# A vision-transformer layer with a product-key feed-forward: expert weights by half-height products, four shared PSUM banks

## What was changed

The array sided becomes scaled, without the zero halves, built by one instruction on 128 partitions. Each product takes the 64 partitions of its token's half and writes 32 columns; the two halves write to different PSUM banks. Four banks (pair_ps) serve inner and the weights in turn; the weights go in four steps of two banks with 16 tokens of each half, and one multiply takes both banks of a step.

```diff
-BANK_PAIRS = CHUNK // (2 * BLOCKS)
-BANKS = HALF // BANK_PAIRS
+BANKS = BLOCKS // 4
+STEP = CHUNK // BLOCKS
+STEPS = HALF // STEP
...
-    inner_ps = psum("inner_ps", [P, 2, CHUNK])
-    weight_ps = psum("weight_ps", [P, 2, CHUNK])
+    pair_ps = psum("pair_ps", [P, 4, CHUNK])
...
-    sided = sb("sided", [P, 2 * FAR, 2, BLOCKS, NEAR], F16)
+    scaled = sb("scaled", [P, 2 * FAR, BLOCKS, NEAR], F16)
...
         def inner(i, par):
             for k in range(BANKS):
-                pe.wait_ge(rectified, BANKS * i + k + 1)
+                if k >= 4:
+                    pe.wait_ge(rectified, BANKS * i + k - 3)
                 for n in range(4 * k, 4 * k + 4):
-                    mm = nc.tensor.matmul(inner_ps[:, k % 2, P * (n % 4):P * (n % 4 + 1)], down[:, n, :], xT[par][:],
+                    mm = nc.tensor.matmul(pair_ps[:, k % 4, P * (n % 4):P * (n % 4 + 1)], down[:, n, :], xT[par][:],
                                           start=True, stop=True)
                 mm.then_inc(inner_full, 1)
 
-        def expert_weights(i, banks):
-
-            for k in banks:
-                if k % (BANKS // 2) == 0:
-                    pe.wait_ge(built, 5 * i + 4 + k // (BANKS // 2))
-                pe.wait_ge(weighted, BANKS * i + k + 1)
-                for s in range(BANK_PAIRS):
-                    t = BANK_PAIRS * k + s
+        def expert_weights(i, steps):
+
+            for m in steps:
+                if m == 0:
+                    pe.wait_ge(rectified, BANKS * (i + 1))
+                if m % (STEPS // 2) == 0:
+                    pe.wait_ge(built, 4 * i + 3 + m // (STEPS // 2))
+                if m >= 2:
+                    pe.wait_ge(weighted, STEPS * i + m - 1)
+                for s in range(STEP):
+                    t = STEP * m + s
                     for part in range(2):
-                        mm = nc.tensor.matmul(weight_ps[:, k % 2, 2 * BLOCKS * s:2 * BLOCKS * (s + 1)],
-                                              row_hot[:, t // NEAR, :, t % NEAR],
-                                              sided[:, FAR * part + t // NEAR, :, :, t % NEAR],
-                                              start=(part == 0), stop=(part == 1))
+                        for side in range(2):
+                            rows = slice(CHOSEN * side, CHOSEN * (side + 1))
+                            mm = nc.tensor.matmul(pair_ps[:, 2 * (m % 2) + side, BLOCKS * s:BLOCKS * (s + 1)],
+                                                  row_hot[rows, t // NEAR, :, t % NEAR],
+                                                  scaled[rows, FAR * part + t // NEAR, :, t % NEAR],
+                                                  start=(part == 0), stop=(part == 1))
                 mm.then_inc(weight_full, 1)
...
         def body(i, pair, par, ahead):
-            expert_weights(i, range(2))
+            expert_weights(i, range(1))
             if ahead >= 2:
                 score_keys(i + 2, par)
-            expert_weights(i, range(2, BANKS))
+            expert_weights(i, range(1, STEPS))
...
-            for side in range(2):
-                rows = slice(CHOSEN * side, CHOSEN * (side + 1))
-                shape = [CHOSEN, 2, FAR, BLOCKS * NEAR]
...
-                nc.vector.tensor_tensor(dst, hot.rearrange("p a f (b n) -> p a f b n", n=NEAR), weight, ALU.mult)\
-                  .then_inc(built, 1)
+            shape = [P, 2, FAR, BLOCKS * NEAR]
...
+            nc.vector.tensor_tensor(scaled[:], hot.rearrange("p a f (b n) -> p a f b n", n=NEAR), weight, ALU.mult)\
+              .then_inc(built, 1)
...
-        def weigh(i, k):
-
-            dve.wait_ge(rectified, 2 + BANKS * i + BANKS)
-            dve.wait_ge(weight_full, BANKS * i + k + 1)
-            v = vals[:].rearrange("p n (s t) -> p s n t", s=2)[:, :, :, BANK_PAIRS * k:BANK_PAIRS * (k + 1)]
-            nc.vector.tensor_tensor(v, weight_ps[:, k % 2, :].rearrange("p (t s n) -> p s n t", s=2, n=BLOCKS), v,
-                                    ALU.mult).then_inc(weighted, 1)
+        def weigh(i, m):
+
+            dve.wait_ge(rectified, BANKS * (i + 1))
+            dve.wait_ge(weight_full, STEPS * i + m + 1)
+            v = vals[:].rearrange("p n (s t) -> p s n t", s=2)[:, :, :, STEP * m:STEP * (m + 1)]
+            src = pair_ps[:, 2 * (m % 2):2 * (m % 2) + 2, :].rearrange("p s (t n) -> p s n t", n=BLOCKS)
+            nc.vector.tensor_tensor(v, src, v, ALU.mult).then_inc(weighted, 1)
...
-            for k in range(BANKS):
+            for m in range(STEPS):
                 if ahead >= 1:
-                    weigh(i + 1, k)
-                if k == 1 and finish_before is not None:
+                    weigh(i + 1, m)
+                if m == 0 and finish_before is not None:
                     finish(*finish_before)
-                if ahead >= 2 and k < DECIDE:
-                    decide(i + 2, k)
+                if ahead >= 2:
+                    decide(i + 2, 2 * m)
+                    decide(i + 2, 2 * m + 1)
```

More of the change, by code:

```diff
@@ L937, in _ @@
         mm.then_inc(key_folded, 1)
-        flat = weight_ps[:].rearrange("p a b -> p (a b)")
+        flat = pair_ps[:].rearrange("p a b -> p (a b)")
         for s in range(SLOTS):
@@ L943, in _ @@
         pe.wait_ge(key_copied, 1)
-        pe.wait_ge(ffn_setup, 7)
+        pe.wait_ge(ffn_setup, 6)
         pe.wait_ge(bias_loaded, 16 * BIAS_PARTS)
@@ L992, in expert_weights @@
                 mm.then_inc(weight_full, 1)
         def up_product(i):
-            pe.wait_ge(weighted, 2 + BANKS * (i + 1))
+            pe.wait_ge(weighted, STEPS * (i + 1))
             pe.wait_ge(finished, i + 1)
@@ L1048, in copy_choices @@
         def copy_choices(j):
-            act.wait_ge(built, 5 * j)
+            act.wait_ge(built, 4 * j)
             act.wait_ge(choices_turned, j + 1)
@@ L1057, in rectify @@
                 act.wait_ge(inner_full, BANKS * i + k + 1)
-                nc.scalar.activation(vals[:, 4 * k:4 * k + 4, :].rearrange("p n t -> p (n t)"), inner_ps[:, k % 2, :],
+                nc.scalar.activation(vals[:, 4 * k:4 * k + 4, :].rearrange("p n t -> p (n t)"), pair_ps[:, k % 4, :],
                                      ACT.Relu, scale=1.0 / SCALE).then_inc(rectified, 1)
@@ L1119, in _ @@
         copy_x(1, 1, False)
-        pool.wait_ge(ffn_setup, 7)
+        pool.wait_ge(ffn_setup, 6)
         decode(0)
@@ L1135, in _ @@
     def _(dve):
-        dve.sem_inc(rectified, 2)
-        dve.sem_inc(weighted, 2)
         dve.sem_inc(finished, 1)
@@ L1151, in _ @@
         dve.wait_ge(key_folded, 2)
-        src = weight_ps[0:1, :, :].rearrange("p a b -> p (a b)")
+        src = pair_ps[0:1, 0:2, :].rearrange("p a b -> p (a b)")
         nc.vector.tensor_copy(bkey_row[:, 0, :], src).then_inc(bias_parts, 1)
@@ L1161, in _ @@
         dve.wait_ge(bias_parts, 4)
-        nc.vector.memset(sided[:], 0.0).then_inc(ffn_setup, 1)
-        dve.wait_ge(ffn_setup, 7)
+        dve.wait_ge(ffn_setup, 6)
         def search(j):
@@ L1253, in build_blocks @@
             dve.wait_ge(low_ready, j + 1)
-            dve.wait_ge(built, 5 * j + 1)
-            for side in range(2):
-                rows = slice(CHOSEN * side, CHOSEN * (side + 1))
-                shape = [CHOSEN, 2, FAR, BLOCKS * NEAR]
[L1258 to L1262, removed]
-                nc.vector.tensor_tensor(dst, hot.rearrange("p a f (b n) -> p a f b n", n=NEAR), weight, ALU.mult)\
-                  .then_inc(built, 1)
+            dve.wait_ge(built, 4 * j + 1)
+            shape = [P, 2, FAR, BLOCKS * NEAR]
+            hot = block_hot[:].rearrange("p f b n -> p f (b n)")[:, None, :, :].broadcast_to(shape)
+            weight = weight16[:].rearrange("p a (f n) -> p (a f) n", n=NEAR)
+            weight = weight[:, :, None, :].broadcast_to([P, 2 * FAR, BLOCKS, NEAR])
+            nc.vector.tensor_tensor(scaled[:], hot.rearrange("p a f (b n) -> p a f b n", n=NEAR), weight, ALU.mult)\
+              .then_inc(built, 1)
         def build_rows(half):
```

## What the kernel has to compute

```python
h = embed(x)                                   # 8 images x 1024 tokens x 128
h = layernorm(h + attention(h))                # 16 heads, causal
# feed-forward over 4096 experts, 8 heads with 8 chosen experts each:
s1, s2 = q1 . keys[:, 0], q2 . keys[:, 1]      # 64 keys a side
s1t, i1 = top_k(s1, 8); s2t, i2 = top_k(s2, 8)
scores, best = top_k(all sums s1t + s2t, 8)
indices = i1 * 64 + i2 at best
inner = x . w_down[indices]
vals = relu(inner) * softmax(scores)
h = layernorm(h + sum over chosen of vals * w_up[indices])
```

## Baseline

| what | us |
|---|---|
| time, median of 3 (lowest to highest) | 3752.89 (3752.16 to 3757.0) |
| the profiled execution's own time; its span | 3743.79; 3742.0 |
| PE, PEld, DVE, ACT, POOL busy over the span | 3087.6, 2072.9, 2885.2, 1429.9, 1330.4 |
| in 2950 to 3700 us (750 us of feed-forward): PE, PEld, DVE, ACT busy | 626.48, 562.26, 722.47, 250.29 |
| one tile: start of row_hot's first build to that of the next tile's (3010.63 to 3038.86) | 28.23 |
| in 2200 to 3700 us, PE's waits ahead of the weight products: on DVE vals; on DVE row_hot | 115.3; 109.9 |

### One profiled run, no edit

One profiled execution on the slowest core, in us unless ns is written; L12 is line 12 of the kernel. 1 busy time (PEld: TensorE's weight loads), 2 busy tenths in 40 slices (PEclk: granted clock), 3 DMA queues, 4 the chain that ended last, 5 costly groups with the idle time before them and its releaser, 6 DMA issues.

```text
span 3742.0 us, 79130 instructions
## 1 busy us (share of the span) xinstructions
PE 3087.6 (83%) x28105; PEld 2072.9 (55%) x28168; DVE 2885.2 (77%) x7872; ACT 1429.9 (38%) x2690; POOL 1330.4 (36%) x868
## 2 busy tenths in 40 slices
PE   6889888888888888888658888888888888888888
PEld 3334343343434334343247777777777777777777
DVE  3556656656665755666379999999999999999997
ACT  0444445444444544444323233233233333332332
POOL 0566646656565655656511111111111111111110
PEclk8999999999999999999879999999999999999999
DMA  2110111111011011011010000000000000000000
GB/s 55 36 36 22 34 35 31 25 37 35 19 38 36 21 35 36 24 31 36 20 36 3 2 2 3 2 2 2 3 2 2 3 2 2 2 3 2 2 3 4
DMA packets 60358, 67.84 MB, mean 18 GB/s; under 512 B 23090, under 2 KB 33231, under 8 KB 59999
## 3 DMA queue, kind: packets, MB, share of 16 engines
q1 hardware_dynamic: 60190, 65.56, 7.0%
HBM read 10.45 MB, written 4.19 MB: 4 GB/s over the span
## 4 chain that ended last, share of the span: by engine, by line
DVE 34%; issue 12%; PE 3%; DVEq 1%; ACT 0%; DMA 0%; SPq 0%; ACTq 0%
DVE ranks L1176 5%; DVE row_hot L1270 4%; DVE sided L1263 4%; DVE vals L1278 4%; DVE tops L1171 4%; DVE place L1189 2%; DVE block_hot L1251 2%; PE weight_ps L988 2%; DVE match L1194 1%; DVE best L1184 1%; DVE coded L1205 1%; DVE expert L1226 1%; DVE cand L1179 1%; DVE choice L1218 0%; PE up_ps L1000 0%
## 5 line engine op out<-in xcount | busy, mean ns | idle before, releaser
L663 DVE TENSOR_REDUCE maxima<-wide 128x1 f32<-128x768 f32 (+6 forms) x704 | 686.8, 1025 | 415.9 <-PE wide L389 413.9
L556 ACT ACTIVATE probs<-score 128x512 f32<-128x512 f32 (+3 forms) x1536 | 707.4, 490 | 697.0 <-PE score L416 370.0
L594 POOL TENSOR_TENSOR sums<-sums,probs 128x2048 f32<-128x2048 f32 (+3 forms) x256 | 776.1, 3032 | 118.1 <-ACT probs L556 94.7
L413 PE MATMUL score<-stack 98*128 98x512 f16 (+3 forms) x1536 | 506.8, 348 | 114.8 <-ACT probs L556 103.3
L988 PE MATMUL weight_ps<-sided,row_hot 128*128 128x64 f16 x8192 | 353.7, 203 | 288.1 <-DVE row_hot L1270 144.9
L1058 ACT ACTIVATE vals<-inner_ps 128x512 f32<-128x512 f32 x512 | 306.1, 598 | 669.4 <-PE inner_ps L975 669.4
L1102 POOL CAST ranksf<-ranks 128x128 f32<-128x128 uint32 x64 | 22.4, 350 | 1508.6 <-DVE ranks L1176 1508.6
L387 PE MATMUL wide<-stack 96*128 96x512 f16 (+3 forms) x1536 | 432.3, 357 | 127.1 <-DMA stack<-parts 96.9
L988 PEld LDWEIGHTS weight_ps<-sided,row_hot 128*128 128x128 f16 x8192 | 306.7, 104 | 370.1 <-DVE vals L1278 166.4
L975 PE MATMUL inner_ps<-xT,down 128*128 128x128 f32 x4096 | 479.5, 278 | 0.7 <-ACT vals L1058 0.7
L1000 PE MATMUL up_ps<-up,vals 128*128 128x128 f32 x4096 | 476.6, 278 | 0.0
(11 more groups left out here) (119 smaller groups left out, 3596.5 us busy)
## 6 DMA issues: line engine op xcount, KB each, us to landing
stack<-parts SPq DMA_DIRECT2D x768, 64.0 KB, 2.0
out_dram<-result SPq DMA_DIRECT2D x64, 64.0 KB, 1.5
down<-in_downT_dram SPq DMA_DIRECT2D x1, 2048.0 KB, 9.9
stack<-neg_parts SPq DMA_DIRECT2D x64, 8.0 KB, 1.8
x_next<-in_xT_dram SPq DMA_DIRECT2D x8, 116.0 KB
x_here<-in_xT_dram SPq DMA_DIRECT2D x8, 116.0 KB
peT<-in_peT_dram SPq DMA_DIRECT2D x1, 512.0 KB, 5.6
peb<-in_pe_dram SPq DMA_DIRECT2D x1, 512.0 KB, 6.7
```

The lines of the kernel that those rows point to most:

```text
L413: mm = nc.tensor.matmul(e[:, 0:w], ks[0:EXACT + PARTS, h, P * kt:P * (kt + 1)], qs[0:EXACT + PARTS, h, q0:q0 + w], start=True, stop=not di ...
L556: nc.scalar.activation(probs[u % RING][:, h, 0:w], score[h % 2][:, 0:w], ACT.Exp)\
L594: nc.gpsimd.tensor_tensor(dst, dst, src, ALU.add).then_inc(pool_sums, 1)
L663: nc.vector.tensor_reduce(maxima[:, heads[0]:heads[0] + n, qt], src, AX_X, ALU.max)\
```

## Measured

Change in run time: -1.5%.

| what | before | after |
|---|---|---|
| time, median, us (lowest to highest) | 3752.52 (3742.28 to 3757.0) | 3694.66 (3692.97 to 3695.04) |
| profiled execution's own time; its span, us | 3743.79; 3742.0 | 3695.04; 3693.3 |

The ratio is 0.9849, 95% interval [0.9828, 0.9869]: 58 us less, 0.9 us for each of the 64 tiles.

A forecast was written before the change was run, and what follows sets the result against it. VectorE's floor would fall to about 25.6 us a tile, leaving TensorE's chain as the bound: 16.5 plus 10.3 to 11.3 us. The 64 tiles save 25 to 90 us, likeliest about 75: 3678 us, range 3605 to 3780.

The forecast's parts named there:

- VectorE bounds the stage, and the second build goes: Feed-forward stage: VectorE works through nearly all of a 28.2 us tile; two 2.29 us builds on 64 partitions become one on 128.
- Four multiplies for eight save some 0.3 us a tile: VectorE's multiplies in the feed-forward stage: four of 1024 elements replace eight of 512, saving some 0.3 us.
- Half-height products cost 25 to 29 ns each, a step of 64 1.6 to 1.9 us: TensorE's weight products: 256 of 32 columns replace 128 of 64, whose cost was at most 36 ns each.
- this bound (1.1 us): TensorE's step of 64 weight products: about 1.1 us if the two row halves overlap fully.
- Its stretch from the first step to the end of the last multiply: Steps, key scores, decisions and multiplies on TensorE's and VectorE's new chain: 10.3 to 11.3 us a tile.
- After the last multiply come the last decision and the turn of the choices: Start of the new chain: the last decision, now behind the last multiply, about 0.25 us, then turn_choices 0.6 us.
- Up_product and inner take 14.8 us: TensorE's chain between turn_choices and the last rectify: 14.8 us, within about 16.5 us before the first step.
- the sum of 26.8 to 27.9 us a tile: The new chain of a tile: about 16.5 us before the first step plus 10.3 to 11.3 us from there.
- a single tile of 28.2 us: The feed-forward tile of the kernel before, taken as 28.2 us, with VectorE working through nearly all of it.
- TensorE's chain would take back much of VectorE's gain: Feed-forward tile: TensorE's chain of 26.8 to 27.9 us stands above VectorE's floor of about 25.6 us.
- the forecast floor of 3590 us: The kernel's time at VectorE's floor of about 25.6 us a tile: 3590 us in all.

## Looking back

### Why the prediction was right in its outcome, and where its steps missed

The prediction was 3678 us (3605 to 3780), faster; measured were 3694.66 us, 58 us and 1.5% less (ratio 0.9849 [0.9828, 0.9869]). The main cause of the gain is that VectorE, which bounded the feed-forward stage, builds the block weights once on 128 partitions instead of twice on 64, at 2.29 us each time: with two builds put back alone the kernel took 3747.33 us, 1.0008 [0.9996, 1.002] of the kernel before.

- **VectorE bounds the stage, and the second build goes: right.** One build of 128 partitions takes 2.29 us, as long as one of 64. VectorE was busy 722 of 750 us before and 679 of 750 after.
- **Four multiplies for eight save some 0.3 us a tile: right.** The next instruction starts 1.13 us after a big one and 0.60 us after a small one; four times (2 x 0.60 - 1.13) is 0.28 us.
- **Half-height products cost 25 to 29 ns each, a step of 64 1.6 to 1.9 us: wrong, they are half that.** A step took 0.97 us, 12.7 ns a product. With both products of a pair on the same half of the array the step took 1.76 us, 25.2 ns a product, and the kernel 3785.21 us, slower than before. So the halves overlap nearly in full; the prediction had named this bound (1.1 us) and not taken it, and no row stood behind the price that it took. Its stretch from the first step to the end of the last multiply, 10.3 to 11.3 us (its terms as listed add to 10.4 to 11.7, with the decisions at nothing), measured 9.2 us (3008.56 to 3017.77). With both products on one half, so at the price that the prediction took, the stretch was 10.8 us (2948.86 to 2959.65), inside its bounds, and yet the kernel 1.1% slower than before: the gain rests on an overlap that the sum did not count. The Trainium skill, page "TensorE: Matmul & The Clock Gate", section "Why this matters for your kernels", says that products on distinct row groups run concurrently; this trace agrees, 12.7 ns against 25.2.
- **After the last multiply come the last decision and the turn of the choices: right in kind and size.** The turn began 0.18 us behind the multiply and took 0.65 us. With the decisions put ahead of the last multiply the kernel took 3673.57 us, 15 to 21 us less than the change.
- **Up_product and inner take 14.8 us: wrong, and this is the term that held the gain back.** The sum took them from one tile of before, at the upper clock. But in the changed kernel TensorE idled 2.89 us for the decision; its granted clock fell from 1.00 to 0.50 (2.4 to 1.2 GHz), and up_product took 8.6 us on average (552.1 us over 64 tiles) for 7.4 before. The quick products are the smaller part of that idle stretch: with both products on one half it was still 1.85 us, and a product of up_product took 306 ns on average, for 304 in the changed kernel and 278 before. The clock in that run had in one tile already fallen during the weight products (0.61 in a microsecond with TensorE busy throughout), so the pause is not all that goes ahead of a fall. By the traces, the larger part of the stretch is the new order, in which two double multiplies and three decisions of VectorE stand between TensorE's last weight products and the turn; no run took that order back whole. With four dummy products in the idle stretch up_product took 7.31 us, and the kernel 3619.82 us, 0.9657 [0.9634, 0.968] of the kernel before: the lower clock costs the change 72 to 75 us, more than the gain that it left.

So it was luck that the sum of 26.8 to 27.9 us a tile met the measured mean (27.7 us: 18 tiles between the turns at 2216.37 and 2714.46 us): two misses had opposite signs, one to two microseconds too much for the products, over one too little for up_product. The sum was also set against a single tile of 28.2 us, while the kernel before took 28.5 us a tile on average (49 tiles between the turns at 2198.69 and 3593.55 us); that alone hid some 15 us of the gain. The forecast that TensorE's chain would take back much of VectorE's gain held, but for a reason that it did not give. Of the 160 us or so between the time before and the forecast floor of 3590 us, 58 came, some 75 lie in the clock, and the rest was not taken apart; ScalarE's table load ahead of the key scores, which holds TensorE up 0.67 us in every second tile, is one candidate, and it was not tried.

### What to carry to other kernels

When work leaves the bounding engine, ask how long the other engine will now stand idle and what it runs right behind that: here two double multiplies and a late decision left TensorE idle just ahead of the longest product of the tile, which then began at half the clock. Zero rows that pad a contraction are worth removing if the two halves then sit on different rows of the array (here they also write to different banks, which no run changed); here the padding also cost VectorE a second build. Fill a stretch with few, long instructions, and look at the instruction queue after adding any to a long loop.

### What the runs showed of the hardware

- Pairs of a weight load and a product of 32 columns went 12.7 ns apart on alternating halves of the array, 25.2 ns on one half; products of 64 columns at full height went 30.5 ns apart. The Trainium skill, page "TensorE: Matmul & The Clock Gate", section "Wait — 56ns, not 53.3ns?", puts a floor of about 25 ns on the distance of two starts however narrow the product; the run on one half agrees (25.2 ns), and the alternating one goes below it.
- In the changed kernel up_product ran at the lower clock level for some 3 us behind an idle 2.89 us (8.55 us for 7.31), and it did so too behind an idle 1.87 us with the 0.57 us turn and another 0.66 us behind it (8.80 us). With 0.88 and 0.54 us of idling around the dummy products it took 7.31 us. With both products of a pair on one half the granted clock fell (0.61 in 2956 to 2957 us) while TensorE still went through its short products without a pause, so idling is not the only thing ahead of a fall.
- A loop of two tiles that moved 117 instruction packets with 4 dummy products a tile (8 matmul records) moved 287 with 20 of them, 156 of these between 2200 and 3600 us (11 with 4), and showed stalls of up to 3.6 us on TensorE.
